# A graph network on eight cores: all five engines' step orders rewritten, every instruction kept

**Trace summary.** The page is one execution under the profiler, slowest core; times in us unless marked ns, Lnnn a source line. Parts: engine busy times, 40 slices in busy tenths (PEclk is TensorE's granted clock), DMA queues, the critical chain, the costliest instruction groups (busy, mean ns, idle before and its releaser), DMA issues. The chain is left out here.

```text
span 435.1 us, 9042 instructions; the slowest of 8 cores (423.6 to 435.1 us)
## 1 busy us (share of the span) xinstructions
PE 394.7 (91%) x3274; PEld 339.7 (78%) x3274; DVE 309.8 (71%) x688; ACT 256.1 (59%) x516; POOL 94.3 (22%) x93
## 2 busy tenths in 40 slices
PE   7776899998999998999999999988788999999981
PEld 7666788876788886787988988877678888888860
DVE  4799877899537768738678996977356875553565
ACT  1361699998986856998698886773212424121220
POOL 2469000323210205114600120011068010010221
PEclk9886699999999998999999999998998999999996
DMA  6993655750000088103045700000391000000011
GB/s 167 278 285 71 166 102 113 193 135 1 2 2 2 2 180 199 35 2 98 1 95 150 184 13 2 2 2 0 112 271 54 0 2 2 0 2 0 2 49 49
DMA packets 21900, 32.86 MB, mean 76 GB/s; under 512 B 2784, under 2 KB 10464, under 8 KB 21856
## 3 DMA queue, kind: packets, MB, share of 16 engines
q1 hardware_dynamic: 21856, 32.28, 29.2%
HBM read 14.44 MB, written 1.05 MB: 36 GB/s over the span
## 5 line engine op out<-in xcount | busy, mean ns | idle before, releaser
L887 ACT ACTIVATE encoder_prob<-encoder_prob,encoder_low 128x512 f32<-128x512 f32 x128 | 91.6, 719 | 16.7 <-DVE encoder_low L1071 16.3
L718 PE MATMUL encoder_turn_bank<-shared_ident,encoder_prob 128*128 128x128 f32 x512 | 73.1, 280 | 3.6 <-ACT encoder_prob L887 3.0
L718 PEld LDWEIGHTS encoder_turn_bank<-shared_ident,encoder_prob 128*128 128x128 f32 x512 | 59.4, 143 | 15.9 <-ACT encoder_prob L887 5.7
L893 ACT ACTIVATE encoder_probT<-encoder_turn_bank 128x512 f32<-128x512 f32 x80 | 45.9, 591 | 19.1 <-PE encoder_turn_bank L718 18.5
L1071 DVE CUSTOM_DVE_ANT_0 encoder_prob<-encoder_score_bank,shared_no_edge 128x512 f32<-128x512 f32 x64 | 42.6, 686 | 11.9 <-PE encoder_turn_bank L718 9.9
L1071 DVE CUSTOM_DVE_ANT_0 encoder_prob<-encoder_score_bank,shared_bias_arrived 128x512 f32<-128x512 f32 x64 | 42.5, 685 | 11.7 <-PE encoder_turn_bank L718 6.6
L711 PE MATMUL encoder_score_bank<-encoder_stack 128*128 128x512 f32 x128 | 49.3, 448 | 0.7 <-DMA encoder_stack<-shared_parts 0.4
L1079 DVE COPY encoder_probT<-encoder_turn_bank 128x512 f32<-128x512 f32 x48 | 33.0, 687 | 6.2 <-PE encoder_turn_bank L718 6.1
L731 PE MATMUL encoder_mix_bank<-encoder_probT,encoder_value 128*32 128x128 f32 x1024 | 35.0, 280 | 0.4 <-DVE encoder_probT L1079 0.4
L731 PEld LDWEIGHTS encoder_mix_bank<-encoder_probT,encoder_value 128*32 128x32 f32 x1024 | 26.7, 111 | 8.9 <-issue 7.5
L711 PEld LDWEIGHTS encoder_score_bank<-encoder_stack 128*128 128x128 f32 x128 | 22.3, 195 | 4.7 <-DVE encoder_low L1071 1.7
(11 more groups left out here) (373 smaller groups left out, 1080.0 us busy)
## 6 DMA issues: line engine op xcount, KB each, us to landing
encoder_stack<-shared_parts SPq DMA_DIRECT2D x64, 128.0 KB, 2.4
encoder_stack<-shared_adj SPq DMA_DIRECT2D x48, 128.0 KB, 2.4
encoder_stack<-encoder_hidden SPq DMA_DIRECT2D x16, 128.0 KB, 4.2
shared_xres<-x SPq DMA_DIRECT2D x4, 256.0 KB, 4.4
shared_gelu<-adj SPq DMA_DIRECT2D x1, 1024.0 KB, 13.1
shared_adj_arrived<-adj SPq DMA_DIRECT2D x1, 1024.0 KB, 15.5
shared_w1l_arrived<-L_gnn_w SPq DMA_DIRECT2D x1, 1024.0 KB, 15.7
shared_w2l_arrived<-L_gnn_w SPq DMA_DIRECT2D x1, 1024.0 KB, 17.9
```

The costliest lines, as they stand in the source:

```text
L718: mm = pe.transpose(turn_bank[:, n % 2, b * P:(b + 1) * P], prob[:, n % PROBS, b * P:(b + 1) * P], ident[:])
L887: act.activation(prob[:, n % PROBS], prob[:, n % PROBS], ACT.Exp, bias=low[s][:, column(i):column(i) + 1], scale=-1.0, accum_out=total[s][ ...
L893: act.activation(probT[:, n // GH % 2, n % GH], turn_bank[:, n % 2], ACT.Copy)\
```

**Timings so far.**

- median of three runs: 439.49 us
- span of the profiled execution, slowest core (core 1): 435.1 us
- spans of the eight cores: 423.6 to 435.1 us
- engine time from first to last instruction, busy share: TensorE, VectorE, ScalarE, GpSimd: 91%, 71%, 59%, 22%
- encoder phase on core 1: 0 to 309 us
- graph phase on core 1: 309 to 435 us
- DMA: 32.86 MB, one queue of SyncE

**Task.**

```
# layer 0: transformer encoder, 8 heads of 32, edge bias, then an MLP of width 1024
q, k, v = (ln(x) @ w + b for each)
attn = softmax(q @ k.T / sqrt(32) + where(adj > 0, 0.1 * edge * adj, -inf))
x1 = x + (attn @ v) @ wo + bo
x  = x1 + gelu(ln(x1) @ w1 + b1) @ w2 + b2
# layer 1: attention, 8 heads, mask only, then a layer norm; no MLP
# layer 2: attention with one head of 256, mask only, layer norm
y = x + softmax(mask(x @ Wq @ (x @ Wk).T / 16)) @ (x @ Wv) @ Wo + bo
# layer 3: for each of 4 edge labels the mean of the neighbours' features, a dense layer, a GRU cell, layer norm
agg = concat(mean over neighbours with label d of hid); out = relu(agg @ Wd.T + bd)
r, z = sigmoid(...); n = tanh(...); x = layer_norm((1 - z) * n + z * hid)
```

**Change tried.** Only the table `ORDERS` changes. Each of its lists holds the same steps as before in another order, in both phases and for all five engines. The lists are long; one or two lines of each place show the form.

```diff
 "dve": """
-    floa.1@0 mask.0@1 wlo.2@0 noedge.0@0 qlo.0@0 qlo.1@0 mask.0@0 wlo.3@0 noedge.0@1 edge.0@0 edge.1@0 qlo.2@0
-    edge.2@0 row.0@0 edge.0@1 edge.1@1 edge.2@1 row.1@0 edge.3@1 qlo.3@0 edge.3@0 row.2@0 linea.1@1 floa.0@1
+    mask.0@1 qlo.0@0 qlo.1@0 norm1.0@1 noedge.0@0 mask.0@0 qlo.2@0 noedge.0@1 edge.0@0 qlo.3@0 row.0@0 row.1@0
+    linea.1@1 floa.0@1 floa.1@1 row.2@0 edge.1@0 edge.2@0 edge.0@1 row.3@0 row.4@0 row.5@0 copy.2@0 edge.1@1
...
 "pool": """
-    ident.0@0 rstd1.0@0 rstd1.0@1 res.0@0 res.0@1 mlpw.0@0 mlpw.1@0 mlpw.2@0 mlpw.3@0 nextsplit.0@2
-    nextsplit.1@2 nextsplit.2@2 rstd2.0@0 addb2.0@0 hi.0@0 hi.1@0 hi.2@0 hi.3@0 hi.4@0 hi.5@0 hi.6@0 hi.7@0
+    ident.0@0 rstd1.0@0 rstd1.0@1 mlpw.0@0 mlpw.1@0 res.0@0 mlpw.2@0 rstd2.0@0 addb2.0@0 res.0@1 hi.0@0
+    nextsplit.0@2 hi.1@0 hi.2@0 nextsplit.1@2 hi.3@0 mlpw.3@0 nextsplit.2@2 hi.4@0 hi.5@0 hi.6@0 hi.7@0
...
 "sp": """
-    loadx.0@0 loadx.1@0 columns.0@0 loadx.0@1 loadx.1@1 firstw.0@0 firstw.1@0 firstw.2@0 rows.0@0 loadadj.0@1
-    loadadj.0@0 firstw.3@0 firstw.4@0 firstw.5@0 stack0.0@0 stack0.1@0 stack0.2@0 stack0.3@0 stack1.0@0
+    loadx.0@0 loadx.1@0 loadx.0@1 columns.0@0 firstw.0@0 firstw.1@0 loadx.1@1 firstw.2@0 loadadj.0@1
+    loadadj.0@0 firstw.3@0 stack0.0@0 stack0.1@0 stack0.2@0 stack0.3@0 stack1.0@0 stack1.1@0 rows.0@0
+    stack1.2@0 stack1.3@0 firstw.4@0 firstw.5@0 stack0.0@1 stack0.1@1 stack0.2@1 stack0.3@1 stack1.0@1
...
 "act": """ (of the graph phase)
-    featshi.0@1 featshi.1@1 qhi.0@1 qhi.1@1 wdhi.0@0 vhi.0@1 vhi.1@1 exp.0@1 exp.1@1 exp.2@1 copyhi.0@1
+    featshi.0@1 featshi.1@1 vhi.0@1 qhi.0@1 qhi.1@1 vhi.1@1 wdhi.0@0 exp.0@1 copyhi.0@1 exp.1@1 copyhi.1@1
```

241 lines of the change are left out of this document (120 added, 121 removed).

**Estimate beforehand.** The prediction saw VectorE, slowed by GpSimd, bounding the start, ScalarE pacing two MLP stretches, and TensorE full after 348 us. Terms -12 - 2 + 0 + 0 - 4 + 0 = -18 took 439.5 to 421.5 us, range 411 to 431.

**After the run.** Change in run time: -5.3%.

The changed kernel takes 414.4 us (median of four runs, 413.3 to 416.9) against 442.6 us for the kernel before (439.1 to 445.7); the ratio is 0.947, with a 95% interval of 0.941 to 0.953. Measured once more, it was 0.946 (0.943 to 0.950). So the gain is 5.3% of 439.5 us, 23 us, where 18 us were forecast; the time lies inside the range of 411 to 431 us.

What follows compares the result with a forecast made beforehand.

Steps and rivals of the forecast that it cites:

- 1. The start: Start of the encoder: late w1 and w2 loads plus the new order bring the ninth `row` earlier, -12 us, ends -17 and -7.
- the 2.7 us behind it: Encoder start: deductions from 14.7 us, 1.4 us for two more `edge` between tiles and 1.3 us for TensorE's low clock.
- 2. The MLPs: Encoder MLPs: four fewer table loads gain 3 us, a slower `lo` loses 1 us; -2 us, ends -5 and +3.
- The 1 us for `lo` beside `mlpw.3`: MLPs: VectorE's `lo.3@0` is slowed by 0.8 us beside GpSimd's `mlpw.3@0`, or waits 2.7 us for one whole piece.
- 3. The tiles in between: Encoder tiles between the other stages: most `turn` follow their `score` as before, 0 us, ends -4 and +4.
- 4. End of the encoder: End of the encoder: path longer by about 2.4 us, offset by one mix less and idle time; 0, ends -2 and +4.
- 5. Start of the graph phase: Graph phase start: earlier Wd and `vhi` bring `row.0@1` sooner and close TensorE's hole; -4 us, ends 0 and -6.
- 6. The rest: After 348 us: TensorE is full and has the same matmuls, 0 us; an uncovered table load costs at most 1.3 us.
- A: Rival, chance 0.2: the start gives only 5 to 7 us, from low clock or gathers as bound; 429 to 432 us.
- B: Rival, chance 0.1: the start and the tiles both give their full ends; 408 to 412 us.
- C: Rival, chance 0.1: four `up` in a row starve ScalarE in the MLPs, cancelling the start's gain; 436 to 440 us.
- D: Rival, chance 0.03: GpSimd's w1 and w2 splits slow `row` and `copy` on VectorE, +26 us; 448 us, slower.

Runs made afterwards that it cites:

- e2: The kernel before with only the loads of w1 and w2 moved behind all 32 gathers of graph 0; ratio to before 0.974.
- e11: The changed kernel with six extra GpSimd instructions beside VectorE's biases, transfers unchanged; ninth `row` at 44.4 us in the mean against 37.1, ratio unclear.
- e1: The changed kernel with w1 and w2 loaded in front of the gathers again; ratio to before 0.973.
- e10: e1 with GpSimd's `res` of graph 0 ahead of its splits, so GpSimd idles; ninth `row` at 45.2 us in the mean against 46.4 in e1, no ratio.
- e4: The changed kernel with one `exp` moved between two `gelu` in each MLP, giving four more table loads; ratio to before 0.958.
- e7: The changed kernel with GpSimd's last w2 split and graph 2's weight splits back ahead of the first MLP; ratio to before 0.952.
- e8: The changed kernel with graph 1's second high part on ScalarE and both low parts on VectorE moved one to three tiles earlier; ratio to before 0.941.

**Why the prediction was right, and where it was not.**

*What bounds the kernel:* four places were named, and most of the gain came from two of them, the start (16.3 us) and the MLPs (4.1 us). The measured sizes below are means over the cores. Parts 1 to 3 gave 7.8 us more than forecast and parts 4 to 6 gave 4.0 us less, so that the sum is nearer to the forecast than its parts are: that much of it is luck.

*1. The start: forecast -12, measured -16.3.* Right in its place and in its first marks: first `row` forecast at 27.7 us, 25.7 to 27.4 measured; second 28.4, measured 27.24 on core 0; `mlpw` after 44 us, measured 50.1; every `edge` at 0.69 us. Wrong in size, by 4 us: by the sum the ninth `row` comes at 43.1 us (40.4, and 2.7 taken off; the list of signs says near 41), and it came at 36.3 to 38.3. The step that failed is "From the second to the ninth `row` took 12.0 us before" and "At that pace", with the 2.7 us behind it: 14.7 us together, where 10.0 were measured on core 0, the two `edge` more included. Those 12.0 us hold a granted clock of 0.72, with GpSimd idle as it is now; TensorE was busy 9.8 of them and VectorE 9.2. The 10.0 us hold a clock of 1.00, with VectorE busy 9.9 of them. I kept the old pace, with the low clock in it, and on top of it deducted 1.3 us for a low clock. How much of the 2.0 us between the two is the clock, no run takes apart. The mechanism, GpSimd beside VectorE, holds (e2 in the old order, e11 in the new one) and is incomplete for the new order: that w1 and w2 in front of the gathers would have held the scores by 2.9 to 7.5 us (e1, e10) stands nowhere in it. I had the loads down as the cause of GpSimd's work only.

*2. The MLPs: forecast -2 (3 gained, 1 lost), measured about -4.* The four table loads are worth 4.1 of their 5.1 us (e4). The 1 us for `lo` beside `mlpw.3` does not show: `lo` was slower, as forecast, and e7 gained nothing by making it fast again. In graph 1, which I had not priced, the longest `lo` lies beside GpSimd's `res`, 2.61 us against 1.07 before; no run tests what that costs.

```profile
165.45 2.61 DVE L1137 TENSOR_TENSOR encoder_hidden<-shared_gelu,encoder_hidden 128x512 fp32r<-128x512 f32 x1
```

By the Trainium skill (ScalarE: Activation LUTs, section "What ACT_TABLE_LOAD costs") the four would have cost 10.6 us with a drain each, an estimate from its 2.66 us for a switch; e4 shows 4.1, and the rows 1.28 us each with nothing behind it.

*3. The tiles in between: forecast 0, ends -4 and +4.* Measured -1.4 us (5.5 less 4.1), within the ends. TensorE's idle time between 100 and 250 us was named as a sign of a loss here and did not grow (it was busy 146.0 us before on core 1, 148.1 now on core 0). The -1.4 us are the sum of a gain and a loss that I had not seen: the gathers of graph 1, which cost the slower four cores 2 to 4 us (e8). ": 16 gathers take 10.5 us" was in my hands; I laid it against the start and not against the second graph, which came 16 us earlier while its gathers came only 12 earlier.

*4. End of the encoder: forecast 0, measured +1.1 us,* within its ends. From the last `row` to the graph phase it is 25.4 us on every core, where before it was 23.5 to 23.8 on five and 25.3 on three. "More than 24 us" was named as a sign of a wrong step, and it was a bad sign: core 1, on which the sums were made, had 25.3 us before the change. The longer path is seen on the five cores alone, and no run tests which of its steps does it. The graph phase begins at 287.6 us on core 0, where 295 were forecast; the start and the MLPs make the difference.

*5. Start of the graph phase: forecast -4, measured -2.3,* within its ends. That is from the first transpose of the phase to the end of TensorE's last `gate`, 111.4 us before and 109.2 now. `row.0@1` comes 13.7 us after the first transpose on core 0 instead of 17.9 on core 1, as forecast, and the hole at the second `score` is gone. The term that was mis-sized is the worth of the hole: it was 3.25 us on core 1 but 2.2 in the mean of the cores, and up to 2.0 us (0.8 in the mean) came back at `mean`, because the `gatebias` sum that had stood first in the phase now stands beside GpSimd's `res`. The diff showed that move; I gave it no line.

*6. The rest: forecast 0, measured +1.2,* from the end of the last `gate` to the end of the program, 12.4 us before and 13.7 now: VectorE's `norm3` ahead of the last `reset`, beside `keep`. "TensorE is full and has the same matmuls" is true until the last matmul and says nothing of the chain behind it.

*The rivals.* A did not come about: on core 0 the clock was 1.00 from the first tile, and up to the ninth `row` no core waited over 0.4 us for a gather. B, the full ends, is near the mark for the start (-16.3 against -17) and not for the whole (414.4 against 408 to 412). C was not seen, the MLPs gained. D fell at the row that it was tied to: `row` is 0.69 us beside GpSimd's splits, as before. By the Trainium skill (SBUF — State Buffer, section "SBUF: two separate sides") one engine has the shared port for a whole instruction; the trace agrees with its number, the 128x2 sum of 1.77 us that ends with GpSimd's `res`. My 0.8 us for a `lo` was a factor where it should have been a wait.

**What to carry to other kernels.**

Two operations that compete for the same port are priced by the length of the other one, not by a factor on their own: a sum of two elements a lane cost 1.8 us here. When a slow stretch is replaced, do not use its pace for the new one; read first which part of that pace (the clock, the neighbour) goes with it. When a stage comes earlier, lay every transfer that feeds the next stage against the new time, and when a load is moved away, price the queue that it leaves as well as the engine that it woke.

**What the hardware showed that I had not expected.**

With w1 and w2 (1 MB each) in flight, gathers that were issued from 18.8 us let TensorE wait until 32.3 us (e1, core 7); without them it had its first score at 25.8 us (changed kernel, core 0, gathers from 18.7 us). `gatebias` took 0.16 us alone, and 1.77 and 0.63 us beside GpSimd. A GpSimd instruction beside VectorE does not always win: in e11 one `noedge` took 1.22 us in the midst of the six, the next 2.25 us.
